# Two headwise attentions: the bias of q, k and v laid in PSUM by a matrix product, and the projection evacuated by ScalarE instead of VectorE

## The chip, the cores and the metric

The kernel is one program on one NeuronCore of a Trainium2 chip. Its engines are PE (TensorE, matrix products, with PEld for its weight loads), DVE (VectorE), ACT (ScalarE), POOL (GpSimd) and SP (SyncE, which issues DMAs). PE writes into PSUM alone; POOL works on SBUF alone here. The metric is the device time of one launch in microseconds, and lower is better.

## The reference

The program is a stack of four attentions and four feed-forward parts on 4096 tokens (4 batches of 1024) of width 128. The change touches the first and the fourth attention. Both attend across the 16 heads of one token, not across tokens:

```python
# first attention
qkv = (jnp.einsum('bsd,de->bse', x, W_qkv) + b_qkv).reshape(B, S, NUM_HEADS, 3 * D_K)
q, k, v = (qkv[..., :D_K], qkv[..., D_K:2 * D_K], qkv[..., 2 * D_K:])
scores = jnp.einsum('bshd,bsgd->bshg', q, k) / np.sqrt(D_K)
attn = jax.nn.softmax(scores, axis=-1)
context = jnp.einsum('bshg,bsgd->bshd', attn, v).reshape(B, S, NUM_HEADS * D_K)
return jnp.einsum('bsd,de->bse', context, W_out) + b_out
# fourth attention: the same core, with
q = x @ Wq + bq
kv = (x @ Wdown + bdown) @ Wup + bup      # latent of width 32
q, k = apply_rope(q), apply_rope(k)       # over the token's position
```

The width of a head is 8, so a token's scores are 16 x 16 numbers, each a sum of 8 products. All of it is fp32.

## The kernel before

Both attentions come from one function, `headwise_attention`; the first calls it plain (names a0_..., in the profile a_...), the fourth with `latent=True` (a3_..., also a_... in the profile). The eight parts of the program run one after the other, with a barrier between them. Within a part each engine has a program of its own, in the order in which it is written, and the engines wait for each other by semaphores. In the trace the instructions of each engine stand in the order of its program.

The 4096 tokens are 32 blocks (`NB`) of 128, one token to a partition. For block i:

- PE `project(i)` (L764) writes q, k, v (128 x 384) into `qkv_ps`, of two buffers. In the fourth attention it writes q, and a latent product (L761), an ACT copy `latent_copy(i)` (L806) and `project_up(i)` (L771) give k and v.
- DVE `evacuate(i)` (L871) adds the bias, held in SBUF broadcast to all partitions, and writes `qkv`, of three buffers.
- POOL (L862) makes the 2048 products of q and k per token, `prod`. In the fourth attention four instructions for the rotation (L842 to L848) stand before it.
- DVE `arguments(i)`: sums of 8 (L877), row maxima (L879), difference (L883). ACT `exponential(i)` (L813).
- DVE `weigh(i)`: sum (L887), reciprocal (L889), probabilities (L893), and the 2048 products with v, `pv` (L900).
- PE `gather(i)` (L785): 16 products with the identity, which sum `pv` over the heads and turn it into `ct_ps`. ACT `copy_context(i)` (L819) copies it to SBUF, PE `output(i)` (L778) multiplies by the output weights, DVE `store(i)` (L905) adds the result to `x`.

In each step i of its loop an engine runs these:

```python
PE:   project(i + 3); project_up(i + 3); gather(i); output(i)
ACT:  exponential(i + 1); latent_copy(i + 3); copy_context(i)
DVE:  evacuate(i + 2); arguments(i + 1); weigh(i); store(i - 1)
POOL: (rotation and) prod of block i, as soon as qkv_read says that evacuate(i) is done
```

Of the kernel before, what the change touches and what calls it, by code (L numbers as in the profile page):

```python
# [7 lines left out]
ALU = mybir.AluOpType  # L8
ACT = mybir.ActivationFunctionType
# [690 lines left out]
def headwise_attention(nc, name, w, c, xn, res, norm, latent=False):  # L700

    NB = TOK // P
    with ExitStack() as ctx:
        s = Scope(nc, ctx, name)
        wqkv = s.sb("wqkv", [P, D if latent else 3 * D])
        bqkv = s.sb("bqkv", [P, 3 * D])
        wo, bo = s.sb("wo", [P, D]), s.sb("bo", [P, 1])
        ident = s.sb("ident", [P, P])
        loads = [(wqkv[:], w["wqkv"]), (bqkv[:], w["bqkv"].broadcast_to([P, 3 * D])), (wo[:], w["wo"]),
                 (bo[:], w["bo"]), (ident[:], c["ident"])]  # L710
# [23 lines left out]
        score, prob = sp_ps[:, 0], sp_ps[:, 1]  # L734

        qkv_full, qkv_read = s.sem("qkv_full"), s.sem("qkv_read")
        prod_ready, scored, topped = s.sem("prod_ready"), s.sem("scored"), s.sem("topped")
# [15 lines left out]
        with nc.Block() as block:  # L753
            @block.tensor
            def _(pe):
                def project(i):
                    x = xn[:, i * P:i * P + P]
                    if latent:
                        if i >= 1:
                            pe.wait_ge(lat_ready, i)  # L760
                        nc.tensor.matmul(lat_ps[:, 0:P], wdown[:], x, start=True, stop=True).then_inc(lat_full, 1)  # L761
                    if i >= 2:
                        pe.wait_ge(qkv_read, i - 1)
                    mm = nc.tensor.matmul(qkv_ps[:, i % 2, 0:wqkv.shape[1]], x, wqkv[:], start=True, stop=True)  # L764
                    if not latent:
                        mm.then_inc(qkv_full, 1)

                def project_up(i):
                    if latent:
                        pe.wait_ge(lat_ready, i + 1)  # L770
                        nc.tensor.matmul(qkv_ps[:, i % 2, D:3 * D], latb[:, i % 2], wup[:], start=True,  # L771
                                         stop=True).then_inc(qkv_full, 1)

# [6 lines left out]
                def gather(i):  # L780
# [6 lines left out]
                    mm.then_inc(ct_full, 1)  # L787

                for i in range(3):
                    project(i)  # L790
                    project_up(i)
# [8 lines left out]
            def _(act):  # L800
                def latent_copy(i):
                    if latent:
                        act.wait_ge(lat_full, i + 1)
                        if i >= 2:
                            act.wait_ge(qkv_full, i - 1)
                        nc.scalar.activation(latb[:, i % 2], lat_ps[:, 0:P], ACT.Identity,  # L806
                                             bias=bdown[:]).then_inc(lat_ready, 1)

                def exponential(i):
                    act.wait_ge(less_ready, i + 1)  # L810
# [9 lines left out]

                for i in range(3):
                    latent_copy(i)
                exponential(0)
                for i in range(NB):
                    if i + 1 < NB:
                        exponential(i + 1)
# [4 lines left out]
            @block.gpsimd  # L831
            def _(pool):
                def rope(i):
                    sl = i % 2
# [30 lines left out]
            def _(dve):  # L865
                def evacuate(i):
                    dve.wait_ge(qkv_full, i + 1)
                    if i >= 3:
                        dve.wait_ge(pv_ready, i - 2)
                        dve.wait_ge(prod_ready, i - 2)  # L870
                    nc.vector.tensor_tensor(qkv[:, i % 3], qkv_ps[:, i % 2, 0:3 * D], bqkv[:], ALU.add).then_inc(qkv_read, 1)  # L871

                def arguments(i):
# [33 lines left out]

                for i in range(2):
                    evacuate(i)
                arguments(0)  # L910
                for i in range(NB):
                    if i + 2 < NB:
                        evacuate(i + 2)
                    if i + 1 < NB:
# [1583 lines left out]
```

## Time and profile before

| | us |
|---|---|
| median of 3 runs | 3462.96 (3458.54 to 3483.19) |
| the profiled execution | 3496.44 |
| its span in the profile | 3494.7 |
| first attention, block 0's projection to the last copy (timeline) | 53.0 to 297.3 |
| fourth attention, the same | 3177.7 to 3431.4 |

Times are in us unless marked ns. The profile's page gives each engine's busy time. The timeline gives single instructions or runs of the same instruction (x32 for 16 fp32 products, which are two instructions each), with start, length, and in brackets how long the engine sat idle before and what ended that. L785 is line 785 of the kernel before. In windows, the clock is the share of full speed that TensorE was granted: 1.00 is 2.4 GHz, 0.50 is 1.2 GHz.

### The profile page before, as it was taken

The numbers are of one execution on the slowest core, as the hardware profiler recorded it, in microseconds if no ns is written. First come the engines' busy times: TensorE is split into PE (matmuls) and PEld (weight loads), VectorE is DVE, ScalarE is ACT, GpSimd is POOL, SyncE is SP. The second block draws the span as 40 slices with busy tenths as digits, with TensorE's granted clock in tenths as the row PEclk, the third lists the DMA queues.
The fourth block names the chain that finished last, engine by engine and source line by source line (L and its number), as shares of the span: only waits on it lengthen the run. The fifth ranks groups of instructions, "written<-read, shape, count | busy, mean of one in ns | idle before, by whom it ended". The sixth has DMA issues, their size and how long they took to land. (4 is left out here: it accounts for less than half of the span.)

```text
span 3494.7 us, 50275 instructions
## 1 busy us (share of the span) xinstructions
PE 2660.0 (76%) x18760; PEld 1745.0 (50%) x18760; DVE 1990.5 (57%) x3101; ACT 1236.4 (35%) x2454; POOL 1142.7 (33%) x975
## 2 busy tenths in 40 slices
PE   5776778786777785788888867758888856657886
PEld 2664555533555431223233237746777756643674
DVE  4996777535777443655656522325555443336994
ACT  1002666534666431355555534410000043411111
POOL 2663455303544201212121136130000071235990
PEclk7997999888999886788888868978998877877996
DMA  1003000000000002010211012230000122210000
GB/s 33 1 1 92 1 2 1 8 0 28 1 1 1 8 0 69 11 56 19 65 48 27 11 61 90 67 92 1 0 0 0 44 75 54 55 48 0 1 1 25
DMA packets 93043, 96.02 MB, mean 27 GB/s; under 512 B 14194, under 2 KB 74642, under 8 KB 91802
## 3 DMA queue, kind: packets, MB, share of 16 engines
q1 hardware_dynamic: 84634, 76.35, 7.5%
q0 software_dynamic: 8192, 16.79, 1.6%
q8 instruction: 134, 2.20, 0.3%
q14 instruction: 83, 0.68, 0.1%
HBM read 52.94 MB, written 39.78 MB: 27 GB/s over the span
## 5 line engine op out<-in xcount | busy, mean ns | idle before, releaser
L599 DVE TENSOR_REDUCE a_tops<-a_ab 128x8 f32<-128x1024 f32 (+1 forms) x304 | 339.8, 1164 | 228.0 <-PE a_ab L280 226.3
L485 ACT ACTIVATE a_pr<-a_st 128x512 f32<-128x512 f32 (+1 forms) x512 | 268.9, 572 | 254.1 <-PE a_st L377 252.8
L785 PE MATMUL a_ct_ps<-a_ident,a_pv 128*128 128x128 f32 x2048 | 282.2, 304 | 76.4 <-DVE a_pv L900 76.4
L785 PEld LDWEIGHTS a_ct_ps<-a_ident,a_pv 128*128 128x128 f32 x2048 | 270.5, 217 | 106.3 <-DVE a_pv L900 104.3
L2142 POOL TENSOR_TENSOR f0w_rnorm<-f0w_clipped,f0w_minus_half 128x16 f32<-128x16 f32 x64 | 185.7, 2901 | 325.7 <-DVE f0w_clipped L2166 320.3
L2070 ACT ACTIVATE f0w_ex<-f0w_sv_ps,f0w_shift,f0w_rnorm 128x128 f32<-128x128 f32 x512 | 185.8, 468 | 197.9 <-DVE f0w_shift L2202 197.9
L280 PE MATMUL a_ab<-a_kx,a_qx 48*128 48x128 bf16 (+3 forms) x1152 | 180.0, 312 | 76.7 <-DVE a_tops L599 41.4
L1269 ACT ACTIVATE f_wc<-f_wall 128x772 f32 x170 | 143.5, 847 | 254.3 <-PE f_y_ps L1215 253.8
L1314 POOL DMA_INDIRECT f_yg<-slots_y,f_slots x128 | 121.4, 949 | 297.9 <-DMA slots_y<-f_y 260.7
L377 PE MATMUL a_st<-a_qx,a_kx 51*128 51x512 bf16 (+3 forms) x768 | 213.4, 377 | 2.7 <-ACT a_pr L485 2.5
L1205 PE MATMUL f_h_ps<-f_xT,f_wc 128*128 128x128 f32 x1360 | 210.9, 307 | 3.8 <-DVE f_xT L1393 3.8
L393 PE MATMUL a_ob<-a_pr,a_vq 128*32 128x512 f32 (+3 forms) x1536 | 203.9, 608 | 10.4 <-ACT a_osum L459 9.7
L1205 PEld LDWEIGHTS f_h_ps<-f_xT,f_wc 128*128 128x128 f32 x1360 | 197.9, 224 | 5.4 <-DVE f_xT L1393 5.3
L862 POOL TENSOR_TENSOR a_prod<-a_qkv 128x2048 f32<-128x2048 f32 x32 | 144.0, 4502 | 135.1 <-DVE a_qkv L871 135.1
L555 POOL TENSOR_SCALAR_AFFINE_SELECT a_pr<-a_pr 128x512 f32<-128x512 f32 x128 | 81.6, 637 | 323.7 <-ACT a_pr L485 245.6
L1306 POOL DMA_INDIRECT slots_x<-f_xt,f_slots x128 | 123.4, 964 | 174.0 <-DVE f_slots L1378 135.6
L2164 DVE TENSOR_REDUCE f0w_norm<-f0w_squares 128x16 f32<-128x1024 f32 x64 | 78.1, 1220 | 155.9 <-ACT f0w_squares L2059 155.9
L1943 PE MATMUL f0w_qk_ps<-f0w_wqkv,f_ht 128*128 128x512 f32 x256 | 134.1, 648 | 36.7 <-PEq L1907 26.9
L819 ACT ACTIVATE a_ct<-a_ct_ps 128x128 f32<-128x128 f32 x64 | 17.8, 278 | 400.1 <-PE a_ct_ps L785 400.1
L280 PEld LDWEIGHTS a_ab<-a_kx,a_qx 48*128 48x128 bf16 x1152 | 78.6, 103 | 160.8 <-DVE a_tops L599 84.0
L877 DVE TENSOR_REDUCE a_sp_ps<-a_prod 128x256 f32<-128x2048 f32 x64 | 146.2, 2285 | 11.7 <-POOL a_prod L862 11.6
L377 PEld LDWEIGHTS a_st<-a_qx,a_kx 51*128 51x128 bf16 x768 | 58.5, 99 | 186.1 <-ACT a_pr L485 80.4
(318 smaller groups left out, 5849.1 us busy)
## 6 DMA issues: line engine op xcount, KB each, us to landing
a_stacked<-a_part SPq DMA_DIRECT2D x48, 256.0 KB, 3.7
f_xin<-slots_x SPq DMA_DIRECT2D x38, 256.0 KB, 3.0
slots_y<-f_y SPq DMA_DIRECT2D x38, 256.0 KB, 2.4
f_wall<-in_f_wall SPq DMA_DIRECT2D x2, 3088.0 KB, 10.7
a_kx<-a_stacked SPq DMA_DIRECT2D x32, 192.0 KB, 3.6
a_qx<-a_stacked SPq DMA_DIRECT2D x32, 192.0 KB, 4.7
slots_x<-f0w_zeros SPq DMA_DIRECT2D x2, 1472.0 KB, 11.7
slots_x<-f0w_zeros SPq DMA_DIRECT2D x1, 2496.0 KB, 15.6
```

The costliest lines, as they stand in the source:

```text
L280: return nc.tensor.matmul(out[:, at * P:(at + n) * P], q[:, g, qb * P:qb * P + P], k[:, g, kb * P:(kb + n) * P], start=start, stop=True, s ...
L377: mm = nc.tensor.matmul(st[:, n % STB, x * (CH - at):(x + 1) * (CH - at)], kx[r:r + M_ROW + 3, u % RING, g, kb * P:kb * P + P], qx[r:r + M ...
L393: mm = nc.tensor.matmul(ob[32 * h:32 * h + 32, at:CH], vq[:, u // QUADS % 2, kb, 4 * (u % QUADS) + h], pr[:, i % PRS, h, at:CH], start=kb ...
L485: nc.scalar.activation(pr[:, i % PRS, e, at:CH], st[:, n % STB, 0:CH - at], ACT.Exp, scale=SCALE8).then_inc(exp_done, 1)
L599: nc.vector.tensor_reduce(out, ab[:, sl, :, 0:cols].rearrange("p j (a n) -> p j a n", n=P), AX.X, ALU.max).then_inc(ab_read["dve"], 1)
L785: mm = nc.tensor.matmul(ct_ps[:, 0:P], pv[:, i % 2, g].rearrange("p h d -> p (h d)"), ident[:], start=g == 0, stop=g == HEADS - 1)
L862: nc.gpsimd.tensor_tensor(prod[:, i % 2], q3, k3, ALU.mult).then_inc(prod_ready, 1)
L877: nc.vector.tensor_reduce(score, prod[:, i % 2], AX.X, ALU.add).then_inc(scored, 1)
L1205: mm = nc.tensor.matmul(h_ps[:, t % HR, j], wc[:, t % WR, j * P:j * P + P], xT[:, b % 2, k], start=True, stop=True)
L1269: nc.scalar.activation(wc[:, t % WR], wall[:].rearrange("p e n -> p (e n)")[:, ds(e * WALL, WALL)], ACT.Copy).then_inc(wc_ready, 1)
L2070: e = nc.scalar.activation(ex[:, sl, par, j], sv_ps[:, sl, par, j * P:j * P + P], ACT.Exp, scale=rnorm[:, sl, h:h + 1], bias=shift[:, sl, ...
L2142: nc.gpsimd.tensor_tensor(rnorm[:, i % 2], clipped[:, i % 2], minus_half[:], ALU.pow).then_inc(rnorm_ready, 1)
```

## The change

The bias is no longer added at the evacuation. A bf16 tile `bparts` of 96 rows is cleared by POOL; DVE then writes the bias into its rows 0, 32 and 64 as three bf16 parts that sum to the fp32 value. PE multiplies it by a tile of ones (`ones`, 96 x 128) into `qkv_ps`, once for each block, before the projection, which adds to it. PE starts a stage only when the parts are written (`bias_step` 5). The evacuation is then a plain copy, and it moves from DVE's program to ACT's, with the waits that it had; DVE loses it. The broadcast load of the bias becomes a load of one row, and a load of the ones is new.

```diff
--- before.py
+++ after.py
@@ -703,10 +703,12 @@
     with ExitStack() as ctx:
         s = Scope(nc, ctx, name)
         wqkv = s.sb("wqkv", [P, D if latent else 3 * D])
-        bqkv = s.sb("bqkv", [P, 3 * D])
+        bqkv, brest = s.sb("bqkv", [1, 3 * D]), s.sb("brest", [1, 3 * D])
+        bmid = s.sb("bmid", [1, 3 * D], BF16)
+        bparts, ones = s.sb("bparts", [96, 3 * D], BF16), s.sb("ones", [96, P], BF16)
         wo, bo = s.sb("wo", [P, D]), s.sb("bo", [P, 1])
         ident = s.sb("ident", [P, P])
-        loads = [(wqkv[:], w["wqkv"]), (bqkv[:], w["bqkv"].broadcast_to([P, 3 * D])), (wo[:], w["wo"]),
+        loads = [(wqkv[:], w["wqkv"]), (bqkv[:], w["bqkv"]), (ones[:], c["onesb"][0:96]), (wo[:], w["wo"]),
                  (bo[:], w["bo"]), (ident[:], c["ident"])]
         if latent:
             RANK = w["wdown"].shape[1]
@@ -733,6 +735,7 @@
         ct_ps, out_ps = s.ps("ct_ps", [P, CH]), s.ps("out_ps", [P, CH])
         score, prob = sp_ps[:, 0], sp_ps[:, 1]
 
+        bias_step, cleared = s.sem("bias_step"), s.sem("cleared")
         qkv_full, qkv_read = s.sem("qkv_full"), s.sem("qkv_read")
         prod_ready, scored, topped = s.sem("prod_ready"), s.sem("scored"), s.sem("topped")
         less_ready, ex_ready, summed, inverted = (s.sem("less_ready"), s.sem("ex_ready"), s.sem("summed"),
@@ -761,15 +764,18 @@
                         nc.tensor.matmul(lat_ps[:, 0:P], wdown[:], x, start=True, stop=True).then_inc(lat_full, 1)
                     if i >= 2:
                         pe.wait_ge(qkv_read, i - 1)
-                    mm = nc.tensor.matmul(qkv_ps[:, i % 2, 0:wqkv.shape[1]], x, wqkv[:], start=True, stop=True)
+                    nc.tensor.matmul(qkv_ps[:, i % 2, 0:3 * D], ones[:], bparts[:], start=True, stop=False,
+                                     skip_group_check=True)
+                    mm = nc.tensor.matmul(qkv_ps[:, i % 2, 0:wqkv.shape[1]], x, wqkv[:], start=False, stop=True,
+                                          skip_group_check=True)
                     if not latent:
                         mm.then_inc(qkv_full, 1)
 
                 def project_up(i):
                     if latent:
                         pe.wait_ge(lat_ready, i + 1)
-                        nc.tensor.matmul(qkv_ps[:, i % 2, D:3 * D], latb[:, i % 2], wup[:], start=True,
-                                         stop=True).then_inc(qkv_full, 1)
+                        nc.tensor.matmul(qkv_ps[:, i % 2, D:3 * D], latb[:, i % 2], wup[:], start=False, stop=True,
+                                         skip_group_check=True).then_inc(qkv_full, 1)
 
                 def output(i):
                     pe.wait_ge(ct_copied, i + 1)
@@ -786,6 +792,7 @@
                                               start=g == 0, stop=g == HEADS - 1)
                     mm.then_inc(ct_full, 1)
 
+                pe.wait_ge(bias_step, 5)
                 for i in range(3):
                     project(i)
                     project_up(i)
@@ -806,6 +813,13 @@
                         nc.scalar.activation(latb[:, i % 2], lat_ps[:, 0:P], ACT.Identity,
                                              bias=bdown[:]).then_inc(lat_ready, 1)
 
+                def evacuate(i):
+                    act.wait_ge(qkv_full, i + 1)
+                    if i >= 3:
+                        act.wait_ge(pv_ready, i - 2)
+                        act.wait_ge(prod_ready, i - 2)
+                    nc.scalar.activation(qkv[:, i % 3], qkv_ps[:, i % 2, 0:3 * D], ACT.Copy).then_inc(qkv_read, 1)
+
                 def exponential(i):
                     act.wait_ge(less_ready, i + 1)
                     if i >= 2:
@@ -818,10 +832,15 @@
                         act.wait_ge(out_full, i - 1)
                     nc.scalar.activation(ct[:, i % 2], ct_ps[:, 0:P], ACT.Copy).then_inc(ct_copied, 1)
 
-                for i in range(3):
-                    latent_copy(i)
+                latent_copy(0)
+                latent_copy(1)
+                evacuate(0)
+                latent_copy(2)
+                evacuate(1)
                 exponential(0)
                 for i in range(NB):
+                    if i + 2 < NB:
+                        evacuate(i + 2)
                     if i + 1 < NB:
                         exponential(i + 1)
                     if i + 3 < NB:
@@ -830,6 +849,8 @@
 
             @block.gpsimd
             def _(pool):
+                nc.gpsimd.memset(bparts[:], 0.0).then_inc(cleared, 1)
+
                 def rope(i):
                     sl = i % 2
                     v4 = qkv[:, i % 3, 0:2 * D].rearrange("p (n a b) -> p n a b", a=2, b=HD // 2)
@@ -863,13 +884,6 @@
 
             @block.vector
             def _(dve):
-                def evacuate(i):
-                    dve.wait_ge(qkv_full, i + 1)
-                    if i >= 3:
-                        dve.wait_ge(pv_ready, i - 2)
-                        dve.wait_ge(prod_ready, i - 2)
-                    nc.vector.tensor_tensor(qkv[:, i % 3], qkv_ps[:, i % 2, 0:3 * D], bqkv[:], ALU.add).then_inc(qkv_read, 1)
-
                 def arguments(i):
                     dve.wait_ge(prod_ready, i + 1)
                     if i >= 1:
@@ -905,12 +919,17 @@
                     nc.vector.scalar_tensor_tensor(out=res[:, cols], in0=out_ps[:, 0:P], scalar=bo[:],
                                                    in1=res[:, cols], op0=ALU.add, op1=ALU.add).then_inc(out_added, 1)
 
-                for i in range(2):
-                    evacuate(i)
+                dve.wait_ge(cleared, 1)
+                nc.vector.tensor_copy(bparts[0:1], bqkv[:]).then_inc(bias_step, 1)
+                dve.wait_ge(bias_step, 1)
+                nc.vector.tensor_tensor(brest[:], bqkv[:], bparts[0:1], ALU.subtract).then_inc(bias_step, 1)
+                dve.wait_ge(bias_step, 2)
+                nc.vector.tensor_copy(bmid[:], brest[:]).then_inc(bias_step, 1)
+                dve.wait_ge(bias_step, 3)
+                nc.vector.tensor_copy(bparts[32:33], bmid[:]).then_inc(bias_step, 1)
+                nc.vector.tensor_tensor(bparts[64:65], brest[:], bmid[:], ALU.subtract).then_inc(bias_step, 1)
                 arguments(0)
                 for i in range(NB):
-                    if i + 2 < NB:
-                        evacuate(i + 2)
                     if i + 1 < NB:
                         arguments(i + 1)
                     weigh(i)
```

ACT's program, first attention, after the start of the loop. Before:

```order
L813 ACTIVATE a_ex_ps<-a_less 128x256
L819 ACTIVATE a_ct<-a_ct_ps 128x128
L813 ACTIVATE a_ex_ps<-a_less 128x256
L819 ACTIVATE a_ct<-a_ct_ps 128x128
L813 ACTIVATE a_ex_ps<-a_less 128x256
L819 ACTIVATE a_ct<-a_ct_ps 128x128
```

ACT's program at the same place, now (L821 is the evacuation, L827 the exponential, L833 the copy of the context):

```order
L821 ACTIVATE a_qkv<-a_qkv_ps 128x384
L827 ACTIVATE a_ex_ps<-a_less 128x256
L833 ACTIVATE a_ct<-a_ct_ps 128x128
L821 ACTIVATE a_qkv<-a_qkv_ps 128x384
L827 ACTIVATE a_ex_ps<-a_less 128x256
L833 ACTIVATE a_ct<-a_ct_ps 128x128
L821 ACTIVATE a_qkv<-a_qkv_ps 128x384
L827 ACTIVATE a_ex_ps<-a_less 128x256
L833 ACTIVATE a_ct<-a_ct_ps 128x128
```

The copy of block i - 1's context stands directly ahead of the evacuation of block i + 2, which stands ahead of the exponential of block i + 1.

DVE's program, first attention, one step. Before:

```order
L871 TENSOR_TENSOR a_qkv<-a_qkv_ps,a_bqkv 128x384
L877 TENSOR_REDUCE a_sp_ps<-a_prod 128x256
L879 TENSOR_REDUCE a_top<-a_sp_ps 128x16
L883 TENSOR_TENSOR a_less<-a_sp_ps,a_top 128x256
L887 TENSOR_REDUCE a_total<-a_ex_ps 128x16
L889 RECIPROCAL a_inv<-a_total 128x16
L893 TENSOR_TENSOR a_sp_ps<-a_ex_ps,a_inv 128x256
L900 TENSOR_TENSOR a_pv<-a_sp_ps,a_qkv 128x2048
L905 SCALAR_TENSOR_TENSOR all_x<-a_out_ps,a_bo,all_x 128x128
```

In the changed program the same step is the eight last of these, with nothing in place of the first.

ACT's program, start of the fourth attention, now:

```order
L813 ACTIVATE a_latb<-a_lat_ps,a_bdown 32x128 x2
L821 ACTIVATE a_qkv<-a_qkv_ps 128x384
L813 ACTIVATE a_latb<-a_lat_ps,a_bdown 32x128
L821 ACTIVATE a_qkv<-a_qkv_ps 128x384
L827 ACT_TABLE_LOAD
L827 ACTIVATE a_ex_ps<-a_less 128x256
L821 ACTIVATE a_qkv<-a_qkv_ps 128x384
L827 ACTIVATE a_ex_ps<-a_less 128x256
L813 ACTIVATE a_latb<-a_lat_ps,a_bdown 32x128
L833 ACTIVATE a_ct<-a_ct_ps 128x128
```

The evacuation of block 0 stands behind the latent copy of block 1. The table load stands, as before, directly ahead of the first exponential.

## Rows read from the trace of the kernel before

**Rows 1.** The page of the whole execution: span and count of instructions.

```profile
span 3494.7 us, 50275 instructions
```

**Rows 2.** Waits from 60 to 280 us (first stage): us in total, times, longest.

```profile
ACT a_ct L819 <- PE a_ct_ps L785: 194.7, 29, 9.2
POOL a_prod L862 <- DVE a_qkv L871: 80.2, 29, 3.1
...
DVE a_sp_ps L877 <- POOL a_prod L862: 4.1, 2, 3.3
```

**Rows 3.** Timeline of one block, first stage: start us, us, engine, line, operation, [idle before].

```profile
155.89 2.29 DVE L900 TENSOR_TENSOR a_pv<-a_sp_ps,a_qkv 128x2048 f32<-128x2048 f32 x1
...
158.24 3.84 PE L785 MATMUL a_ct_ps<-a_ident,a_pv 128*128 128x128 f32 x32 [0.41 <-DVE a_pv L900]
158.36 0.55 DVE L871 TENSOR_TENSOR a_qkv<-a_qkv_ps,a_bqkv 128x384 f32<-128x384 f32 x1
158.82 2.29 DVE L877 TENSOR_REDUCE a_sp_ps<-a_prod 128x256 f32<-128x2048 f32 x1
158.98 4.50 POOL L862 TENSOR_TENSOR a_prod<-a_qkv 128x2048 f32<-128x2048 f32 x1 [2.75 <-DVE a_qkv L871]
...
162.11 0.28 ACT L819 ACTIVATE a_ct<-a_ct_ps 128x128 f32<-128x128 f32 x1 [5.20 <-PE a_ct_ps L785]
162.28 0.38 ACT L813 ACTIVATE a_ex_ps<-a_less 128x256 f32<-128x256 f32 x1
...
163.14 2.29 DVE L900 TENSOR_TENSOR a_pv<-a_sp_ps,a_qkv 128x2048 f32<-128x2048 f32 x1
```

**Rows 4.** Timeline, first stage: two other runs of the 16 gather products.

```profile
121.96 5.47 PE L785 MATMUL a_ct_ps<-a_ident,a_pv 128*128 128x128 f32 x32 [1.91 <-DVE a_pv L900]
...
281.55 6.55 PE L785 MATMUL a_ct_ps<-a_ident,a_pv 128*128 128x128 f32 x32 [2.56 <-DVE a_pv L900]
```

**Rows 5.** Gather products alone, by window: us, PE busy, PEld busy, clock, DMA, GB/s.

```profile
158.20:165.40 7.20, 3.84 (x32) 3.65 (x32) 1.00 0.00 0
281.50:288.30 6.80, 6.55 (x32) 6.37 (x32) 0.58 0.00 0
```

**Rows 6.** Timeline: products pv of blocks 0 and 30 in both stages, first copy.

```profile
68.59 2.29 DVE L900 TENSOR_TENSOR a_pv<-a_sp_ps,a_qkv 128x2048 f32<-128x2048 f32 x1
...
77.05 0.28 ACT L819 ACTIVATE a_ct<-a_ct_ps 128x128 f32<-128x128 f32 x1 [9.15 <-PE a_ct_ps L785]
...
286.00 2.29 DVE L900 TENSOR_TENSOR a_pv<-a_sp_ps,a_qkv 128x2048 f32<-128x2048 f32 x1
...
3198.81 2.29 DVE L900 TENSOR_TENSOR a_pv<-a_sp_ps,a_qkv 128x2048 f32<-128x2048 f32 x1
...
3420.48 2.29 DVE L900 TENSOR_TENSOR a_pv<-a_sp_ps,a_qkv 128x2048 f32<-128x2048 f32 x1
```

**Rows 7.** Timeline, last attention stage: one block from evacuation to the score product.

```profile
3312.92 0.55 DVE L871 TENSOR_TENSOR a_qkv<-a_qkv_ps,a_bqkv 128x384 f32<-128x384 f32 x1
...
3313.55 0.73 POOL L842 TENSOR_TENSOR a_cosqk<-a_qkv,a_cos 128x256 f32<-128x256 f32 x1 [0.43 <-DVE a_qkv L871]
...
3315.87 4.49 POOL L862 TENSOR_TENSOR a_prod<-a_roped 128x2048 f32<-128x2048 f32 x1
```

**Rows 8.** Groups of ACT by form: us busy, mean ns, idle before.

```profile
L485 ACT ACTIVATE a_pr<-a_st 128x384 f32<-128x384 f32 x128 | 57.7, 492 | 44.3 <-PE a_st L377 44.1
```

**Rows 9.** Groups of DVE, POOL and PE by form (other stages).

```profile
L1381 DVE TENSOR_TENSOR f_past<-f_iota,f_end 1x273 f32<-1x273 f32 x2 | 0.9, 431 | 0.1
...
L510 POOL MEMSET a_vq<- 128x256 f32 x1 | 0.5, 527 | 0.1
...
L280 PE MATMUL a_ab<-a_kx,a_qx 48*128 48x384 bf16 x128 | 27.4, 353 | 13.3 <-DVE a_tops L599 8.3 <-ACT a_raw L443 4.9
```

**Rows 10.** Timeline, start of the last attention stage.

```profile
3180.27 0.56 DVE L871 TENSOR_TENSOR a_qkv<-a_qkv_ps,a_bqkv 128x384 f32<-128x384 f32 x1 [3.67 <-PE a_qkv_ps L771]
...
3180.84 0.36 ACT L806 ACTIVATE a_latb<-a_lat_ps,a_bdown 32x128 f32<-32x128 f32 x1 [2.08 <-PE a_lat_ps L761]
```

## The prediction

> **What bounds the kernel now.** The profiled execution took 3496.44 us, of which the profile shows a span of 3494.7 [rows 1]; the median of the three timed runs is 3462.96. I make the sum as a difference on the profiled execution and add it to the median, since six of the eight parts of the program are not touched. The two headwise attentions take about 244 and 254 us of it. A measurement of this kernel can tell about 1% from no change, which is 35 us.
>
> I read the waits of the steady part of the first attention first [rows 2]. DVE waited for POOL's product 4.1 us in all, in 2 of some 30 blocks, and for nothing else that is worth a line. ACT waited 194.7 us for the gather products, POOL 80.2 us for DVE's evacuation. So DVE sets the pace. The timeline of one block gives its step [rows 3]: pv starts at 155.89 and the next at 163.14, 7.25 us. In that step the evacuation takes 0.46 (158.36 to the reduction at 158.82). The reader should see two more things there. The evacuation of block i + 2 starts 0.18 after pv of block i - 1 ends (155.89 + 2.29 = 158.18), and POOL, released by it, ends the product at 158.98 + 4.50 = 163.48, over 2 us before DVE can want it. ACT's copy of the context starts at 162.11, which is 3.93 after the end of pv, because the 16 gather products take 3.84.
>
> **What is removed.** DVE loses 0.46 per block. With nothing else changed its step would be 7.25 - 0.46 = 6.79.
>
> **What the move costs: a longer loop.** The order of the instructions puts ACT's evacuation of block i + 2 behind its copy of the context of block i - 1. Before, the evacuation waited for pv of block i - 1 alone; now it also waits until PE has gathered that pv and ACT has copied it. Nine tenths of ACT's time in this stage is waiting, 194.7 of 220 us [rows 2], but it waits in its order, with the evacuation queued behind the wait. POOL waits for the evacuation, and DVE for POOL. I close the loop from the end of pv(i - 1):
>
> - gather, and start of the copy: 3.93 [rows 3]
> - from the copy's start to the next ACT instruction: 162.28 - 162.11 = 0.17 [rows 3]
> - evacuation on ACT: 0.49. The trace of before has no such copy; the nearest row is an ACT instruction on 128 x 384 elements of PSUM, 492 ns [rows 8]. On DVE it took 0.55 [rows 3]; the two ends differ by 0.06
> - hand-over to POOL: 158.98 - (158.36 + 0.55) = 0.07 [rows 3]
> - POOL's product: 4.50 [rows 3]
> - hand-over to DVE, taken as the same: 0.07
> - DVE from the reduction's start to the end of pv(i + 1): 163.14 + 2.29 - 158.82 = 6.61 [rows 3]
>
> The sum is 15.84, and it leads from pv(i - 1) to pv(i + 1), two blocks. Before, two blocks took 14.50. So the loop, and not DVE's own 2 x 6.79 = 13.58, sets the pace: 7.92 per block. Odd and even blocks need not be evenly spaced. DVE runs the second block of a pair right behind the first, 6.79 later, and then waits out the rest, 9.05, for POOL.
>
> In the fourth attention the rotation lies on the same loop. From the first rotation instruction to the end of the product POOL takes 3315.87 + 4.49 - 3313.55 = 6.81 [rows 7] in place of 4.50: the loop is 18.15, 9.07 per block.
>
> How much that is over 32 blocks: pv(0) to pv(30) is 15 turns of the loop (the last block's arguments are ready early, so block 31 is not in it). Before, pv(0) ended at 70.88 and pv(30) at 288.29, 217.4 us; in the fourth attention 3201.10 and 3422.77, 221.7 us [rows 6]. Now 15 x 15.84 = 237.6 and 15 x 18.15 = 272.3. That is **+20.2 and +50.6 us**.
>
> **TensorE's clock, now on the path.** The gather took 3.84 at a granted clock of 1.00 [rows 3, 5]. But it took 5.47 in another block, after PE had been idle for 1.91, and 6.55 after 2.56 idle us, at a granted clock of 0.58, near the 1.2 GHz level [rows 4, 5]. Of the blocks 1 to 28 of the first stage 10 were of the 5.47 kind. The very first, after more than 10 idle us, had its copy 77.05 - 70.88 = 6.17 after the end of pv, 2.24 over the usual 3.93 [rows 6]. Before, nobody waited for a slow gather in the first attention: the steps stayed at 7.25. Now each us of it is a us of the loop. And the pauses get longer. A gather with its copy, output product and projection keeps PE 7.25 - 1.91 = 5.34 of a step, the new bias product adds some 0.35 [rows 9], and the long interval of a pair is 9.05: a pause of 3.4 in the first attention, and one that can be over 2 us longer in the fourth. I take the common slow gather, 5.47 - 3.84 = 1.63, for one gather of each pair in the first attention and the 2.24 of the long pause in the fourth: 15 x 1.63 = **+24.5** and 15 x 2.24 = **+33.6 us**. The ends are 0 and 6.55 - 3.84 = 2.71 per pair, which is 0 and +81.3 for both stages together. The second gather of a pair follows a pause of about 1 us and lies in the slack of its own loop.
>
> **The start of each stage.** PE waits for the bias parts. POOL clears 96 x 384 bf16 elements (a clear of 128 x 256 fp32 took 0.53 [rows 9]), then DVE runs five instructions on one row of 384 in series. A DVE instruction on 1 x 273 took 0.43 [rows 9], one on 128 x 384 0.55 [rows 3]; with a hand-over of 0.07 each, 2.5 to 3.1 in all, and a clear of 0.2 to 0.5. Of that, some ends before PE could start, and copies may be quicker than additions: I take 2.5, within 1.5 and 3.6. The first bias product adds 0.35 before the first projection (the 48 x 384 bf16 product took 353 ns [rows 9]). In the fourth attention the first evacuation stands behind the second latent copy: it started at 3180.27, and would now start about 3180.84 + 0.17, 0.74 later [rows 10]. Together 2 x 2.9 + 0.7 = **+6.5 us**.
>
> **What costs nothing.** The other 31 bias products of a stage run behind the output product, in PE's pause; without that cover they would cost 0.35 a block. The table load stands ahead of an exponential that waits for DVE in any case. The loads change by one row and one small tile and are issued ahead of the layernorm, which runs meanwhile. The tail of a stage (last gather, copy, output) is as before.
>
> **The sum.** 20.2 + 50.6 + 24.5 + 33.6 + 6.5 = **+135 us**. The profiled execution would be 3632 and the median 3463 + 135 = **3598**.
>
> **Rivals.**
>
> A, the clock gives less: slow gathers stay as rare as now, or fall on the block of a pair that has slack. Then the loop alone costs 20.2 + 50.6 + 6.5 = 77: **3540**. For it speaks that the 3.84 gathers are still the majority; against it, that the longest pauses shown, 1.91, 2.56 and over 10 us, were each followed by a slow one. 0.20, for 3540 to 3570.
>
> B, the clock gives more: each first gather of a pair runs near 1.2 GHz, 2.71 in both stages. 3540 + 81 = **3621**. The one row for it followed a pause of 2.56 [rows 4], shorter than those to come. 0.16.
>
> C, the evacuation is not held up, and the change does what a lighter DVE suggests. The place is ACT's evacuation: it would have to start so early that 0.49 + 0.07 + 4.50 + 0.07 later DVE is just free, which is 2 x 6.79 - 6.61 = 6.97 after the end of pv. That is 1.84 after it. It starts at 3.93 + 0.17 = 4.10; the gather would have to take 1.6 instead of 3.84. If it were so, the first attention would gain 30 x 0.46 = 13.8. In the fourth the loop would run from pv through the evacuation (0.06 hand-over, then 0.49 + 0.07 + 6.81 + 0.07 + 6.61 = 14.1, 7.06 per block against 7.39 now), a gain of 9.9. Less the start, 6.5: 17 us faster, **3446**, not slower than before. For it speaks ACT's idle time, 194.7 of 220 us [rows 2]; against it, that all of that idle time lies ahead of the copy that now stands before the evacuation. 0.04.
>
> The idle share of ACT [rows 2] is what makes the change look free. The Trainium skill's page "TensorEngine Tiling (Array Packing)", section "PSUM Bottleneck", advises to use both ScalarE and VectorE for evacuating PSUM. By that advice the time would be C's 3446; by the order of the rows it is 3598. The trace of before does not bear the advice out for this place, since the idle engine is waiting in its order.
>
> **How the numbers follow.** Forecast 0.55, A 0.20, B 0.16, C 0.04, and 0.05 for what I have not seen. The range 3540 to 3630 takes in A's and B's ends and the scatter of the start; it leaves out C and the rest. Faster by over 1%: 0.02. Within 1%: 0.04 (C). Slower by over 1%: 0.94.
>
> **What would show it.** Right: ACT's evacuation starts about 0.17 after the copy's start in nearly every block; DVE's idle time ahead of the reduction (L891 there), released by POOL, grows from 4.1 to tens of us, more in the fourth attention; steps between pv's alternate, 6.8 and 9 to 10.7, and 6.8 and 11 to 14. The evacuation row reads 0.49. PE starts some 2.5 later than its barrier lets it. Wrong: even steps near 6.8 (C), or gathers of 3.84 in the long loop (A). What would spoil the sum most is the clock term, 58 of 135 us; next, if the loops of odd and even blocks disturb each other so that both intervals grow.

## The result and the profile after

The changed kernel takes 3601.89 us (median of 4 runs, 3584.03 to 3625.24), the kernel before 3473.07 (4 runs, 3458.54 to 3488.23). The ratio is 1.0374, with a 95% interval of 1.0293 to 1.0456: the change makes the kernel slower by 129 us. The profiled executions are 128.8 apart as well, 3625.24 against 3496.44. Some executions of a kernel are in a slower state, and the ratios in this document come from the others alone, so a ratio is not exactly the quotient of the medians beside it.

The page of the kernel after, which answers to [rows 1]:

```profile
span 3623.5 us, 50417 instructions
```

Its waits in the steady part of the first attention, to be read beside [rows 2] (there 220 us of it, here 270):

```profile
ACT a_ct L833 <- PE a_ct_ps L791: 192.8, 29, 9.8
POOL a_prod L883 <- ACT a_qkv L821: 135.6, 30, 9.5
...
DVE a_sp_ps L891 <- POOL a_prod L883: 62.0, 16, 7.0
```

ACT's wait for the gather is about what it was. What is new is the third row: DVE waits for POOL's product in 16 of some 31 blocks, 62.0 us in place of 4.1. In the fourth attention, over 310 us, the same row reads:

```profile
DVE a_sp_ps L891 <- POOL a_prod L883: 95.8, 15, 6.4
```

The timeline of one pair of blocks in the first attention, which answers to [rows 3] (L821 is the evacuation, L833 the context's copy, L883 POOL's product, L891 the reduction, L914 pv):

```profile
213.96 2.29 DVE L914 TENSOR_TENSOR a_pv<-a_sp_ps,a_qkv 128x2048 f32<-128x2048 f32 x1
...
216.31 5.32 PE L791 MATMUL a_ct_ps<-a_ident,a_pv 128*128 128x128 f32 x32 [5.08 <-DVE a_pv L914]
...
220.75 2.29 DVE L914 TENSOR_TENSOR a_pv<-a_sp_ps,a_qkv 128x2048 f32<-128x2048 f32 x1
221.67 0.28 ACT L833 ACTIVATE a_ct<-a_ct_ps 128x128 f32<-128x128 f32 x1 [8.40 <-PE a_ct_ps L791]
221.84 0.48 ACT L821 ACTIVATE a_qkv<-a_qkv_ps 128x384 f32<-128x384 f32 x1
...
222.41 4.52 POOL L883 TENSOR_TENSOR a_prod<-a_qkv 128x2048 f32<-128x2048 f32 x1 [7.59 <-ACT a_qkv L821]
...
223.14 3.80 PE L791 MATMUL a_ct_ps<-a_ident,a_pv 128*128 128x128 f32 x32
226.96 2.29 DVE L891 TENSOR_REDUCE a_sp_ps<-a_prod 128x256 f32<-128x2048 f32 x1 [3.66 <-POOL a_prod L883]
226.97 0.28 ACT L833 ACTIVATE a_ct<-a_ct_ps 128x128 f32<-128x128 f32 x1 [4.36 <-PE a_ct_ps L791]
...
231.29 2.29 DVE L914 TENSOR_TENSOR a_pv<-a_sp_ps,a_qkv 128x2048 f32<-128x2048 f32 x1
```

The loop of the prediction can be followed row by row. pv of block 16 ends at 213.96 + 2.29 = 216.25. Its gather takes 5.32 after a pause of 5.08, the copy starts at 221.67, the evacuation of block 19 0.17 later, POOL 0.57 after that, and DVE, which had been idle for 3.66, starts the reduction at 226.96. pv of block 18 ends at 233.58, 17.33 after the first. The pv in between ended at 223.04, 6.79 after the first: one step of 6.79, one of 10.54. Its own gather ran at full clock (3.80) and its evacuation at 227.15 came early enough for the next step. All 15 pairs of both stages are like that, with one step of 6.5 to 6.8 and one long one. In the first attention the long steps are 10.39 to 11.97, in the fourth 13.27 to 13.84.

The granted clock of the two gathers of this pair, of blocks 16 and 17, from the windows (us, PE busy, PEld busy, DVE, ACT, POOL, clock, DMA share, GB/s), which answers to [rows 5]:

```profile
216.30:221.64 5.34, 5.32 (x32) 5.13 (x32) 5.17 (x8) 0.00 (x0) 0.00 (x0) 0.71 0.00 0
223.10:227.00 3.90, 3.83 (x33) 3.64 (x32) 0.24 (x2) 0.03 (x1) 3.83 (x1) 1.00 0.02 6
```

The slow gather lies in a stretch of 0.71, between the two levels of 1.2 and 2.4 GHz, and the other runs at 1.00, the upper level.

The same loop in the fourth attention, which answers to [rows 7]:

```profile
3403.65 2.29 DVE L914 TENSOR_TENSOR a_pv<-a_sp_ps,a_qkv 128x2048 f32<-128x2048 f32 x1
...
3412.20 0.28 ACT L833 ACTIVATE a_ct<-a_ct_ps 128x128 f32<-128x128 f32 x1 [8.93 <-PE a_ct_ps L791]
3412.38 0.48 ACT L821 ACTIVATE a_qkv<-a_qkv_ps 128x384 f32<-128x384 f32 x1
...
3412.94 0.72 POOL L863 TENSOR_TENSOR a_cosqk<-a_qkv,a_cos 128x256 f32<-128x256 f32 x1 [6.90 <-ACT a_qkv L821]
...
3415.26 4.49 POOL L883 TENSOR_TENSOR a_prod<-a_roped 128x2048 f32<-128x2048 f32 x1
...
3419.79 2.29 DVE L891 TENSOR_REDUCE a_sp_ps<-a_prod 128x256 f32<-128x2048 f32 x1 [6.38 <-POOL a_prod L883]
...
3424.13 2.29 DVE L914 TENSOR_TENSOR a_pv<-a_sp_ps,a_qkv 128x2048 f32<-128x2048 f32 x1
```

From the copy (L833) at 3412.20 over evacuation and rotation to the end of POOL's product it is 7.55, then DVE starts after 6.38 idle us. pv to pv is 20.48.

The start of the first attention (L852 to L930 prepare the bias parts, L767 is the bias product):

```profile
53.26 0.41 POOL L852 MEMSET a_bparts<- 96x384 bf16 x1 [52.73 <-POOLq L75]
53.70 0.35 DVE L923 CAST a_bparts<-a_bqkv 1x384 bf16<-1x384 f32 x1 [1.56 <-POOL a_bparts L852]
...
55.33 0.55 DVE L930 TENSOR_TENSOR a_bparts<-a_brest,a_bmid 1x384 bf16<-1x384 f32 x1
...
55.94 0.50 PE L767 MATMUL a_qkv_ps<-a_bparts,a_ones 96*128 96x384 bf16 x1 [4.52 <-DVE a_bparts L930]
...
57.76 0.49 ACT L821 ACTIVATE a_qkv<-a_qkv_ps 128x384 f32<-128x384 f32 x1 [23.79 <-PE a_qkv_ps L769]
```

PE, which could have started when POOL did, starts 2.68 later, and the first evacuation follows at 57.76.

By stages, each from the timelines of the two profiled executions, in us:

| | before | after | difference | forecast |
|---|---|---|---|---|
| first attention: last layernorm row to the end of pv(0) | 19.00 | 21.75 | +2.8 | +2.9 |
| pv(0) to pv(30) | 217.4 | 265.6 | +48.2 | +44.7 |
| pv(30) to the last store | 9.9 | 12.5 | +2.6 | 0 |
| fourth attention: the same three | 24.50 | 28.04 | +3.5 | +3.6 |
| | 221.7 | 306.3 | +84.6 | +84.2 |
| | 9.6 | 11.9 | +2.3 | 0 |
| all between the two stages | 2878.4 | 2863.0 | -15.4 | 0 |
| the rest | | | +0.2 | 0 |

The two stages cost 144 us; 15 of them are taken back in this pair of executions by the parts that are not touched. Those parts scatter by themselves (last section): of the nine kernels profiled for this document, the kernel before happened to have the slowest execution of them, 2878.4.

### The profile page after: what moved, and what is told of

The parts are those of the page before. It is cut to its first block and busy times, and to the rows that moved or that the text cites. A ratio compares the mean times of both kernels' runs of the same rounds, so it can differ in the third digit from the quotient of the medians.

```text
span 3623.5 us, 50417 instructions
## 1 busy us (share of the span) xinstructions
PE 2687.2 (74%) x18824; PEld 1783.7 (49%) x18824; DVE 1967.9 (54%) x3047; ACT 1261.4 (35%) x2518; POOL 1142.2 (32%) x977
## 5 line engine op out<-in xcount | busy, mean ns | idle before, releaser
L791 PE MATMUL a_ct_ps<-a_ident,a_pv 128*128 128x128 f32 x2048 | 311.8, 324 | 122.9 <-DVE a_pv L914 122.9
L791 PEld LDWEIGHTS a_ct_ps<-a_ident,a_pv 128*128 128x128 f32 x2048 | 301.5, 237 | 152.3 <-DVE a_pv L914 145.8
L891 DVE TENSOR_REDUCE a_sp_ps<-a_prod 128x256 f32<-128x2048 f32 x64 | 146.5, 2289 | 175.8 <-POOL a_prod L883 175.7
L883 POOL TENSOR_TENSOR a_prod<-a_qkv 128x2048 f32<-128x2048 f32 x32 | 143.6, 4490 | 135.6 <-ACT a_qkv L821 135.6
L833 ACT ACTIVATE a_ct<-a_ct_ps 128x128 f32<-128x128 f32 x64 | 17.8, 278 | 425.7 <-PE a_ct_ps L791 425.7
L914 DVE TENSOR_TENSOR a_pv<-a_sp_ps,a_qkv 128x2048 f32<-128x2048 f32 x64 | 146.7, 2292 | 2.2
## 6 DMA issues: line engine op xcount, KB each, us to landing
f_wall<-in_f_wall SPq DMA_DIRECT2D x2, 3088.0 KB, 10.7
```

What stands on the lines that cost most here:

```text
L791: mm = nc.tensor.matmul(ct_ps[:, 0:P], pv[:, i % 2, g].rearrange("p h d -> p (h d)"), ident[:], start=g == 0, stop=g == HEADS - 1)
L883: nc.gpsimd.tensor_tensor(prod[:, i % 2], q3, k3, ALU.mult).then_inc(prod_ready, 1)
L891: nc.vector.tensor_reduce(score, prod[:, i % 2], AX.X, ALU.add).then_inc(scored, 1)
L914: nc.vector.tensor_tensor(pv[:, i % 2], pgh, vgd, ALU.mult).then_inc(pv_ready, 1)
```

## The experiments

Each comparison has runs of the kernel before on the same chip beside it. "Steps" are the times from one pv to the next.

**e1_early**: the changed kernel with the evacuation put ahead of the copy in ScalarE's program.

```diff
                 evacuate(1)
+                evacuate(2)
                 exponential(0)
                 for i in range(NB):
-                    if i + 2 < NB:
-                        evacuate(i + 2)
                     if i + 1 < NB:
                         exponential(i + 1)
                     if i + 3 < NB:
                         latent_copy(i + 3)
+                        evacuate(i + 3)
                     copy_context(i)
```

> The changed kernel with one thing moved: in ScalarE's program the evacuation of block i + 3 stands ahead of the copy of the context of block i, instead of the evacuation of block i + 2 behind the copy of block i - 1. Same waits, same instructions. Theory (the evacuation queued behind the copy makes the loop): the first attention runs at DVE's own 6.79 per block, the fourth at (0.06 + 0.49 + 0.07 + 6.81 + 0.07 + 6.61) / 2 = 7.06; with the start's 6 us that is 13.8 + 9.9 - 6 = 18 under the kernel before, about 3455, and slow gathers cost nothing. Rival (the evacuation on ScalarE or the bias product is itself what costs): within 20 us of the changed kernel's 3602.

Measured: 3456.09, ratio to before 0.9941 (0.9901 to 0.9981). The timeline of the first attention:

```profile
153.79 2.29 DVE L914 TENSOR_TENSOR a_pv<-a_sp_ps,a_qkv 128x2048 f32<-128x2048 f32 x1
...
156.13 3.84 PE L791 MATMUL a_ct_ps<-a_ident,a_pv 128*128 128x128 f32 x32 [1.28 <-DVE a_pv L914]
156.16 0.49 ACT L821 ACTIVATE a_qkv<-a_qkv_ps 128x384 f32<-128x384 f32 x1 [2.38 <-issue]
156.25 2.28 DVE L891 TENSOR_REDUCE a_sp_ps<-a_prod 128x256 f32<-128x2048 f32 x1
156.73 4.52 POOL L883 TENSOR_TENSOR a_prod<-a_qkv 128x2048 f32<-128x2048 f32 x1 [2.27 <-ACT a_qkv L821]
...
160.01 0.28 ACT L833 ACTIVATE a_ct<-a_ct_ps 128x128 f32<-128x128 f32 x1 [3.36 <-PE a_ct_ps L791]
...
160.58 2.29 DVE L914 TENSOR_TENSOR a_pv<-a_sp_ps,a_qkv 128x2048 f32<-128x2048 f32 x1
```

The evacuation starts at 156.16, 0.08 after the end of pv (156.08), and the copy of the same block's context at 160.01. The reduction follows pv at once, and the step is 6.79. In the fourth attention the steps are 6.79 and 7.34 in turn, 14.13 a pair, where the loop through the buffer was computed as 14.11; eight of its steps are 7.5 to 8.6, most of them one or two blocks after a slow gather. So pv(0) to pv(30) takes 204.5 in the first attention, as expected, but 217.4 in the fourth, 4.3 under before where 9.9 was expected: that slow gathers cost nothing there is refuted. The same instructions on the same engines, with two rows of ACT's program exchanged, gain 0.6% in place of losing 3.7%. In the profiled executions the two stages, starts and tails included, are 9 us shorter than before (493.0 against 502.1); the rest of the gain in whole runs lies in parts that are not touched.

**e2_bias_only**: the bias product kept, the evacuation back on VectorE, at its old place in VectorE's program (only the call is shown).

```diff
-                    nc.scalar.activation(qkv[:, i % 3], qkv_ps[:, i % 2, 0:3 * D], ACT.Copy)
+                    nc.vector.tensor_copy(qkv[:, i % 3], qkv_ps[:, i % 2, 0:3 * D])
```

> One part of the change alone: the bias by the bf16 product, but the evacuation a plain copy on VectorE at its old place. Theory: only the start of each stage is paid (about 2.8 twice), and DVE's copy may take less than the addition's 0.55; 3465 to 3480, no difference from before. Rival (the bias product delays the projection or the gather): over 3500.

Measured: 3478.45, ratio 1.0009 (0.9967 to 1.0052). The start of the stages costs the 2.8 each (21.82 and 27.29 to the end of pv(0), against 19.00 and 24.50), the steps are 7.25 as before, and pv(0) to pv(30) takes 217.1 and 219.8. DVE's plain copy is no quicker than the addition was (median 548 ns for both):

```profile
L880 DVE COPY a_qkv<-a_qkv_ps x64: 545/548/559, 58.5 to 3386.4; 128x384 f32<-128x384 f32 x64
```

**e3_move_only**: the move kept, the bias product and its preparation taken out. This kernel leaves out the bias of q, k and v (the removal of the preparation isn't shown).

```diff
-                pe.wait_ge(bias_step, 5)
...
-                    nc.tensor.matmul(qkv_ps[:, i % 2, 0:3 * D], ones[:], bparts[:], start=True, stop=False,
-                                     skip_group_check=True)
```

> The other part alone: the evacuation on ScalarE as in the changed kernel, with neither the bias product nor the preparation of the bias parts. It leaves out the addition of the bias of q, k and v. Theory: all of the change's cost but the start of the stages: 3602 - 6 = 3596, steps alternating as in the changed kernel. Rival (the bias product is on the loop): near 3473.

Measured: 3591.13, ratio 1.0346 (1.0268 to 1.0423). pv(0) to pv(30) takes 266.3 and 306.0, as in the changed kernel (265.6 and 306.3), and the starts are back at 18.94 and 25.24, the latter 0.74 over before, which is the second latent copy. So the bias product carries none of the loss beyond the starts. The 3596 that was expected is 5 off.

**e4_warm** and **e6_warm2**: the changed kernel, with TensorE kept busy in the long pause by products that nobody reads.

```diff
+                def fill(i, n):
+                    if i % 2 == 0 and i:
+                        for _ in range(n):
+                            nc.tensor.matmul(ct_ps[:, P:P + 3 * D], ones[:], bparts[:], start=True, stop=True)
...
                         project(i + 3)
+                        fill(i, 12)                   # e6_warm2: 20 if latent else 22
                         project_up(i + 3)
+                        if latent:
+                            fill(i, 7)                # e6_warm2: 8
```

> The changed kernel with products that nobody reads, put in TensorE's long pause: in every even block 12 products of 96 x 384 bf16 into unused columns of the context's bank behind the projection, and in the fourth attention 7 more behind the up product. Theory (the clock's fall in the pauses lengthens the loop): gathers take 3.84, the first attention's loop falls from 17.7 to 15.8 and the fourth's from 20.4 to 18.2 per pair, together some 60 us: about 3542. Rival (the slow gathers are not what sets the pace, or the clock doesn't follow the activity): 3602 or above.

Measured: 3613.62, ratio 1.0373 (1.0302 to 1.0443), no gain where 60 us were expected. In the stages' rows pv(0) to pv(30) falls only from 265.6 to 264.9 and from 306.3 to 299.4. PE's rows in the first attention:

```profile
209.78 2.11 PE L798 MATMUL a_ct_ps<-a_bparts,a_ones 96*128 96x384 bf16 x12
215.04 5.47 PE L791 MATMUL a_ct_ps<-a_ident,a_pv 128*128 128x128 f32 x32 [3.14 <-DVE a_pv L922]
```

The fill takes 2.11 and leaves 3.14 of pause, and the gather behind it still takes 5.47, at a granted clock of 0.69. In the kernel before such a gather followed a pause of 1.91 [rows 4]. By itself this run doesn't tell whether the clock or something else sets the 5.47; a longer fill does.

> As e4_warm, with more of the products that nobody reads: 22 in the first attention (3.7 us against the 2.1 that left 3.1 us of pause and the clock low), 20 and 8 in the fourth. Theory: with pauses under about 1 us the clock stays at 2.4 GHz, gathers take 3.84, and loops of some 16.2 and 18.5 per pair take the place of 17.7 and 20.0: about 3560. Rival (the clock is not held by this, or the slow gather isn't what sets the pace): 3600 or above.

Measured: 3566.12, ratio 1.0277 (1.0207 to 1.0348), 6 us from the 3560 expected. PE's rows, the window of the gather behind the fill, and DVE's of pv, in one early pair of the first attention:

```profile
107.78 3.84 PE L791 MATMUL a_ct_ps<-a_ident,a_pv 128*128 128x128 f32 x32
...
114.59 3.84 PE L791 MATMUL a_ct_ps<-a_ident,a_pv 128*128 128x128 f32 x32 [1.31 <-DVE a_pv L922]
...
119.94 3.74 PE L798 MATMUL a_ct_ps<-a_bparts,a_ones 96*128 96x384 bf16 x22
```

```profile
123.60:127.50 3.90, 3.85 (x33) 3.65 (x32) 3.80 (x6) 0.01 (x1) 0.11 (x1) 1.00 0.00 0
```

```profile
105.44 2.29 DVE L922 TENSOR_TENSOR a_pv<-a_sp_ps,a_qkv 128x2048 f32<-128x2048 f32 x1
...
112.25 2.29 DVE L922 TENSOR_TENSOR a_pv<-a_sp_ps,a_qkv 128x2048 f32<-128x2048 f32 x1
...
121.27 2.29 DVE L922 TENSOR_TENSOR a_pv<-a_sp_ps,a_qkv 128x2048 f32<-128x2048 f32 x1
```

The gather behind the fill starts with no pause and takes 3.84, at a granted clock of 1.00, and the next after 1.31 takes 3.84 too. This pv ends at 107.73 and the one two blocks later at 123.56, 15.83: the loop at full clock that was computed as 15.84. Four pairs in a row are like that. Later the fill itself becomes late, since 22 products take 3.74 and the pause they stand in has become about 3.4, and the short steps grow to 7.0 or 8.6; over the stage pv(0) to pv(30) falls from 265.6 to 243.6. In the fourth attention it falls from 306.3 to 286.1; the gathers behind the fill take 3.7 to 3.8 there too, but in 9 of the 15 pairs the other gather is now the slow one:

```profile
3414.53 3.73 PE L791 MATMUL a_ct_ps<-a_ident,a_pv 128*128 128x128 f32 x32
...
3422.02 5.47 PE L791 MATMUL a_ct_ps<-a_ident,a_pv 128*128 128x128 f32 x32 [1.42 <-DVE a_pv L922]
```

So 42 us of the clock's part come back, not all of it. The theory's condition didn't hold as it was put: in the same attention one gather took 5.42 after PE had been idle for only 0.61, so a short pause ahead of it does not by itself keep a gather fast.

**e7_wait_only**: the kernel before, with one wait more.

```diff
                 for i in range(NB):
                     pool.wait_ge(qkv_read, i + 1)
+                    if i >= 3:
+                        pool.wait_ge(ct_copied, i - 2)
```

> The kernel before with one wait more and nothing else: POOL starts on block i only when ScalarE has copied the context of block i - 3. The evacuation stays on VectorE, the bias is added there. Theory (the wait for gather and copy is the cost): the loop is 3.93 + 0.28 + 0.07 + 4.50 + 0.07 + 6.61 = 15.46 at full clock and 17.77 in the fourth attention, 0.4 under the changed kernel's, plus the same slow gathers, without the start of 6 us: 3585, and steps that alternate short and long. Rival (ScalarE or the bias product is needed for the loss): near 3480.

Measured: 3600.57, ratio 1.0384 (1.0312 to 1.0456), as much as the changed kernel's 1.0374, and 16 us over the 3585 expected. The timeline of the first attention:

```profile
197.78 2.29 DVE L902 TENSOR_TENSOR a_pv<-a_sp_ps,a_qkv 128x2048 f32<-128x2048 f32 x1
198.33 0.28 ACT L819 ACTIVATE a_ct<-a_ct_ps 128x128 f32<-128x128 f32 x1 [8.50 <-PE a_ct_ps L785]
...
198.74 4.51 POOL L864 TENSOR_TENSOR a_prod<-a_qkv 128x2048 f32<-128x2048 f32 x1 [6.95 <-ACT a_ct L819]
...
203.28 2.29 DVE L879 TENSOR_REDUCE a_sp_ps<-a_prod 128x256 f32<-128x2048 f32 x1 [2.48 <-POOL a_prod L864]
...
207.61 2.29 DVE L902 TENSOR_TENSOR a_pv<-a_sp_ps,a_qkv 128x2048 f32<-128x2048 f32 x1
...
214.87 2.29 DVE L902 TENSOR_TENSOR a_pv<-a_sp_ps,a_qkv 128x2048 f32<-128x2048 f32 x1
```

POOL had been idle for 6.95 when it starts, 0.41 after the copy (198.33 to 198.74), and DVE's reduction, idle for 2.48, starts 0.03 after POOL's end. From the end of pv at 200.07 to the one two blocks later at 217.16 it is 17.09. pv(0) to pv(30) takes 258.3 and 306.2, 125 us over before for both stages, where the changed kernel is 133 over. In the fourth attention the loop at full clock was computed as 17.77, under the changed kernel's 18.15, but its slow gathers are slower: the first copy of a pair comes 6.50 after pv on average, against 6.19. With the evacuation on VectorE and the bias added there, the wait for the gather's copy alone gives the alternating steps and all but 8 us of what the loop costs.

**e5_early4**: e1_early with four buffers for q, k and v (`i % 4` in place of `i % 3` wherever they are read or written).

```diff
-        qkv = s.sb("qkv", [P, 3, 3 * D])
+        qkv = s.sb("qkv", [P, 4, 3 * D])
...
-                    if i >= 3:
-                        act.wait_ge(pv_ready, i - 2)
-                        act.wait_ge(prod_ready, i - 2)
+                    if i >= 4:
+                        act.wait_ge(pv_ready, i - 3)
+                        act.wait_ge(prod_ready, i - 3)
```

> The kernel of e1_early with four buffers for q, k and v in place of three, so that the evacuation of block i + 3 no longer waits for pv of block i. In e1_early the fourth attention's steps were 6.79 and 7.34 in turn, 14.13 a pair, as the loop through that buffer gives (14.11). Theory: without it DVE's own 6.79 sets the pace there too, 30 x (7.25 - 6.8) = 13 us less: about 3443, ratio to before 0.991. The first attention stays at 6.79. Rival (POOL, busy 6.75 of each step in the fourth attention, or the slow gathers set the pace there): no difference from e1_early.

Measured: 3447.16, ratio to before 0.9952 (0.9923 to 0.9981); 16 us under the kernel before. The fourth attention's pv rows:

```profile
3290.12 2.29 DVE L914 TENSOR_TENSOR a_pv<-a_sp_ps,a_qkv 128x2048 f32<-128x2048 f32 x1
...
3296.91 2.29 DVE L914 TENSOR_TENSOR a_pv<-a_sp_ps,a_qkv 128x2048 f32<-128x2048 f32 x1
...
3303.69 2.29 DVE L914 TENSOR_TENSOR a_pv<-a_sp_ps,a_qkv 128x2048 f32<-128x2048 f32 x1
```

The steps are 6.79 and 6.78, and pv(0) to pv(30) takes 205.1 against 217.4 in e1_early and 221.7 before. That POOL, with 6.75 of work a step, would hold it is refuted. Slow gathers were not put to the test: from block 2 to block 30 every gather of that stage took 3.84 in this execution, so that part of the 12 us under e1_early may be the clock's and not the fourth buffer's. The intervals of the two ratios to before, 0.9941 and 0.9952, overlap: the 12 us between the two are in the stage's rows and not to be told from whole runs, and the 0.991 that was expected lies outside this one's interval. Both versions are about half a per cent faster than the kernel before, with intervals that end below 1, and some 4% faster than the changed kernel.

## Why the prediction was right, and where it was off

**What bounded before.** In the first attention DVE alone: shown. In the fourth most steps were 7.25 too, but ten were 7.4 to 8.3, one or two blocks after a slow gather, some 4 us in all; there DVE had waited for a late projection. With the evacuation off DVE and nothing else in the way its step is 6.79 (e1_early, e5_early4), as subtracted.

**The loop.** Shown from both sides: exchanging two instructions takes it away (e1_early), and adding only its wait to the kernel before brings 125 of 133 us (e7_wait_only). The loop's length at full clock, 15.84, is 15.83 in e6_warm2. In the changed kernel ACT's evacuation starts 0.17 to 0.18 after the copy's start in every block from block 3 on. The evacuation on ACT takes 0.48, taken as 0.49. The Trainium skill's page "TensorEngine Tiling (Array Packing)", section "PSUM Bottleneck", advises both ScalarE and VectorE for evacuation. The trace agrees with it once the evacuation stands ahead of the long wait, 0.9941, and not where it stands behind it, 1.0374.

**The clock's term** was the part that was mis-sized in the first attention. A pair there cost 265.6 / 15 = 17.71, which is 1.87 over the loop where I took 1.63; in the fourth 20.42, 2.27 over it where I took 2.24. All of that excess lies in the first gather of the pair: its copy comes on average 5.81 after pv in the first attention and 6.19 in the fourth, 1.88 and 2.26 over the 3.93 at full clock. The pause was put at 3.4 for the first attention and is 5.0: the forecast pause was that of a loop without the slow gather, and the slow gather itself lengthens it. Copies of the first gathers come 5.3 to 6.9 after pv and not at one common value, so the long steps reach 11.97 where I said 10.7 at most. In the fourth attention the long pause is split in two by the up product: 3.8 ahead of it and 1.5 between it and the gather. That the slow gathers are on the path is shown by e6_warm2. The clock behind it: at a granted clock of 1.00 the gather takes 3.84, at 0.58 6.55 [rows 4, 5]; in the changed kernel it is 3.80 at 1.00 and 5.32 at 0.71. The Trainium skill's page "TensorE: Matmul & The Clock Gate", section "What's actually happening", calls the lower level the default and says that activity releases it. e6_warm2 agrees: 3.84 behind a fill that left no pause, 5.47 behind the 3.14 that e4_warm left. One argument was read too favourably: that each of the longest pauses shown was followed by a slow gather. Rows 4 shows no other gather that followed such a pause. In the first attention of the kernel before, of 16 gathers behind a pause of 1.91 nine were slow and seven took 3.84. That every first gather of a pair became slow was thus forecast on thinner ground than it seems.

**The second gather of a pair** was said to lie in the slack of its own loop. It does, but in the fourth attention by less than I thought: it starts 1.7 after its pv (3414.43 against 3412.73), since PE is still behind from the slow one, its copy comes 5.57 after pv, and about 0.7 of slack is left: its evacuation ends at 3418.96, and POOL takes it up at 3419.71.

**The starts** were 2.8 and 3.5 against 2.9 and 3.6. e2_bias_only pays the 2.8 in each stage without the move, and e3_move_only only the 0.7 of the second latent copy.

**The tails** were put at nothing and cost 2.6 and 2.3: the last long step ends in a slow gather, and nothing overlaps it there.

**The untouched parts** were put at nothing, which is right for their work and not for an execution's time: without the 15 us that they gave back here, the stages' +144 would have been 9 over the forecast's +135, and not 6 under it. The nearness of 3602 to 3598 owes that much to chance. It also owes 10 us to the starting point: the forecast was added to 3463, and with the fourth run the median of the kernel before is 3473, from which the same sum gives 3608.

**The rivals.** A (3540) and B (3621) differ from the forecast by the clock's term alone. Measured it is 15 x (1.87 + 2.27) = 62 us, between the forecast's 58 and B's 81. C's 17 us gain is about what e1_early, which gives C its condition, gained in whole runs (0.6%, 20 us); but its two stages gained 9 us in the profiled executions, since the fourth attention fell short of C's 9.9 by 5.6 and the tails grew.

## What to carry to other kernels

An engine's idle share does not by itself say whether it can take on work: ask what it is waiting for, and whether the new instruction would stand behind that wait. Write the loop down from a result back to the same result, with every hand-over, and compare it with the bound engine's own work for as many blocks; here 15.8 against 14.5 decided, although the new engine was idle nine tenths of the time. Where the inputs allow it, put a moved instruction ahead of the engine's long wait: here the order was free to choose, and it made the difference between 3.7% slower and 0.6% faster.

## What the runs showed of the hardware that I had not expected

- The part between the two stages, the same instructions in each kernel, took 2878.4, 2863.0 and 2816.2 us in three executions; those of the other six kernels lie between these ends. The windows' rows are of the kernel before, the changed one and e5_early4; PE's busy time falls with the total, by 60 of the 62 us between the first and the last, at a granted clock of 0.87 in place of 0.85, and DVE's stays. That the clock is the cause is argued from these figures and was not tested:

```profile
298.20:3176.60 2878.40, 2204.11 (x16128) 1390.07 (x16128) 1502.94 (x2475) 1167.47 (x2264) 785.52 (x779) 0.85 0.11 31
```

```profile
352.00:3215.00 2863.00, 2193.03 (x16128) 1388.65 (x16128) 1502.88 (x2475) 1166.06 (x2264) 785.43 (x779) 0.85 0.11 32
```

```profile
290.70:3106.90 2816.20, 2143.65 (x16128) 1375.39 (x16128) 1502.87 (x2474) 1164.01 (x2264) 786.21 (x779) 0.87 0.11 32
```

- A plain copy of 128 x 384 fp32 from PSUM by DVE takes 548 ns, as long as the addition of two operands.
- The length of the one pause ahead doesn't tell whether a gather will be slow: with 1.31 idle it took 3.84 in e6_warm2's first attention, with 1.42 it took 5.47 in the fourth, and in the kernel before 1.91 went with 5.47 [rows 4] and nearly as often with 3.84.
- The 62 us by which the part between the stages differs are 1.8% of an execution, in parts that no edit touches. That is more than the 0.5% between the last versions and the kernel before, so such a difference needs the medians of many runs, and the rows of the stage that was changed.
